# Transposed attention: row sums as a column of the value products, exponentials in the score ring's PSUM banks, maximum read from PSUM

## The edit

The values are computed with the exponentials as the stationary operand and the context, widened by a column of ones and one of zeros, as the moving one, so that they stand as queries by features with the row sum in column 256. They are read by ScalarE into `vn`, and transposed back by TensorE in an item ("V") of the ring before the output products. The row sums on GpSimd, the product that folded them, and the low half of the diagonal are gone. The maximum is read from PSUM, beside ScalarE's copy to `prob`; the shifted scores are written into the three score banks, exponentiated there, and split from there. The order of the items of the ring changes.

```diff
-        if j in (2, 3) and p >= 2:
-            out.append(("O", 2 * (p - 2) + j - 2, 0))
-        if p % 2 and j in (4, 6):
-            out.append(("X", (p + 1) // 2, (j - 4) // 2))
+        if j == 1 and p >= 2:
+            out.append(("V", p - 2, 0))
+        if j in (2, 3) and p in (1, 2, 4, 7):
+            out.append(("X", {1: 1, 2: 2, 4: 3, 7: 4}[p], j - 2))
+        if j in (4, 5) and p >= 3 and p % 2:
+            out.append(("O", 2 * (p - 2) + j - 4, 0))
...
-        if p % 2 and p < PAIRS - 1 and j in (3, 4):
-            return [("Q", (p + 1) // 2, j - 3)]
+        if p % 2 and p < PAIRS - 1 and j in (2, 3):
+            return [("Q", (p + 1) // 2, j - 2)]
+        if p % 2 == 0 and p >= 2 and j in (5, 6):
+            return [("O", 2 * (p - 2) + j - 5, 0)]
...
+    def score_bank(p, j):
+        return (2 * NG * p + j) % BANKS
+    def exp_bank(p, j):
+        return (2 * NG * p + NG + j) % BANKS
...
         def read_scores(p, j):
             act.wait_ge(score_mm, NG * p + j + 1)
+            if j >= 1:
+                act.wait_ge(max_done, (NG - 1) * p + j)
             if p >= 1:
-                act.wait_ge(prob_low, NG * (p - 1) + j + 1)
-                act.wait_ge(part_ready, part_at(p - 1, max(j, 1)))
+                act.wait_ge(shifted, NG * (p - 1) + j + 1)
...
         def raise_scores(p, j):
-            s = prob[0:rows(j), GROUPS[j][0]:GROUPS[j][-1] + 1]
-            act.activation(s, s, ACT.Exp, scale=ATT_SCALE).then_inc(raised, 1)
+            e = pS[0:rows(j), exp_bank(p, j), 0:len(GROUPS[j]) * COLS]
+            act.activation(e, e, ACT.Exp, scale=ATT_SCALE).then_inc(raised, 1)
...
         def running_max(p, j):
-            dve.wait_ge(score_read, NG * p + j + 1)
-            new = prob[0:rows(j), GROUPS[j][0]:GROUPS[j][-1] + 1]
+            dve.wait_ge(score_mm, NG * p + j + 1)
+            new = pS[0:rows(j), score_bank(p, j), 0:len(GROUPS[j]) * COLS].rearrange("p (c n) -> p c n", n=COLS)
...
         def make_shift(p):
-            for t in range(2):
-                last = dve.scalar_tensor_tensor(out=diag[1][:, t], in0=ident[:], scalar=mx[:, t:t + 1],
-                                                in1=diag[0][:, t].bitcast(F32), op0=ALU.mult, op1=ALU.subtract)
...
         def shift_scores(p, j):
+            if j < BANKS:
+                dve.wait_ge(score_read, NG * p + NG - BANKS + j + 1)
+            else:
+                dve.wait_ge(prob_low, NG * p + j - BANKS + 1)
-            dve.tensor_tensor(s, s, shift[0:rows(j)].unsqueeze(1).broadcast_to([rows(j), n, COLS]), ALU.subtract)\
+            dve.tensor_tensor(e, s, shift[0:rows(j)].unsqueeze(1).broadcast_to([rows(j), n, COLS]), ALU.subtract)\
...
         def probs_low(p, j):
-            dve.tensor_tensor(pT[1][0:rows(j), which], prob[0:rows(j), which], pT[0][0:rows(j), which].bitcast(F32),
+            dve.tensor_tensor(pT[1][0:rows(j), which], e, pT[0][0:rows(j), which].bitcast(F32), ALU.subtract)\
...
         def scores(p, j):
+            if j >= BANKS:
+                pe.wait_ge(score_read, NG * p + j - BANKS + 1)
...
             else:
-                pe.wait_ge(score_read, n - BANKS + 1)
+                pe.wait_ge(prob_low, NG * (p - 1) + NG - BANKS + j + 1)
...
         def value_group(p, j):
             if j == 0 and p >= 1:
-                pe.wait_ge(value_low, p)
+                pe.wait_ge(value_read, p)
-                for ch in range(DC):
-                    pe.matmul(values[ch], l[0], m[0], start=(kt == 0), stop=False)
-                    pe.matmul(values[ch], l[0], m[1], start=False, stop=False)
-                    last = pe.matmul(values[ch], l[1], m[0], start=False, stop=(kt == CT - 1))
+                for t in range(2):
+                    pe.matmul(values[t], l[0], c[0], start=(kt == 0), stop=False)
+                    pe.matmul(values[t], l[1], c[0], start=False, stop=False)
+                    last = pe.matmul(values[t], l[0], c[1], start=False, stop=(kt == CT - 1))
...
+            elif kind == "V":
+                pe.wait_ge(value_read, a + 1)
+                for t in range(2):
+                    for ch in range(DC):
+                        last = pe.transpose(to[:, ch, t * P:(t + 1) * P], vn[:, t, ch * P:(ch + 1) * P], ident[:])
             else:
-                pe.wait_ge(value_low, a // 2 + 1)
+                pe.wait_ge(bank_free, place[("V", a // 2, 0)] + 1)
...
                 if p >= 1:
                     value_group(p - 1, j)
+                if j == 0:
+                    turn_max(p)
                 if j == 1:
-                    turn_max(p)
-                if j == 2:
                     spread_shift(p)
```

More of the change, by code:

```diff
@@ L208, in gpsimd @@
             pool.tensor_tensor(wl[:, m], w[:, m], wh[:, m].bitcast(F32), ALU.subtract).then_inc(wl_pool, 1)
-        for m in (keep["cTh"][0], keep["cTl"][0]):
-            pool.memset(m[:, :, CTX:CPAD].bitcast(F32), 0.0).then_inc(pad_set, 1)
-        pool.wait_ge(pad_set, 2)
+        pool.memset(keep["cNh"][0][:, :, D:D + 1].bitcast(F32), 1.0).then_inc(pad_set, 1)
+        pool.memset(keep["cNh"][0][:, :, D + 1:D + 2].bitcast(F32), 0.0).then_inc(pad_set, 1)
+        pool.memset(keep["cNl"][0][:, :, D:D + 2].bitcast(F32), 0.0).then_inc(pad_set, 1)
+        pool.wait_ge(pad_set, 3)
         pool.wait_ge(ld_bout, 16)
@@ L613, in most_at @@
     def most_at(p):
-        return 3 * p + 1
+        return 2 * p + 1
     def diag_at(p):
-        return 3 * p + 2
-    def rinv_at(p):
-        return 3 * p + 3
+        return 2 * p + 2
     def turn_at(p):
-        return 3 * p + 1
+        return 2 * p + 1
     def shift_at(p):
[L626 to L635, removed]
+        return 2 * p + 2
     def rows(j):
@@ L677, in stage_attention @@
     top = st.sb("top", [P, COLS])
[L678 to L681, removed]
+    diag = st.sb("diag", [P, 2, P])
+    ones = st.sb("ones", [P, P])
+    vn = st.sb("vn", [P, 2, D + 2])
     mx = st.sb("mx", [P, 2])
     rinv = st.sb("rinv", [P, TPB])
-    one = st.sb("one", [P, 1])
     stats = st.sb("stats", [P, TILES, 6])
@@ L689, in stage_attention @@
     pS, pA, pR = keep["pQ"], keep["pA"], keep["pR"]
-    values = [pA[:, 0:COLS], pR[:, 0, 0:COLS]]
+    values = [pA[:, 0:D + 2], pR[:, 0, 0:D + 2]]
     turned = pS[:, 3, 0:COLS].rearrange("p (t n) -> p t n", n=P)
     shift = pS[:, 3, COLS:2 * COLS]
-    sums = pS[:, 3, 0:2]
     gru = keep["gru"]
@@ L702, in stage_attention @@
     bank_full, bank_high, bank_free = st.sem("bank_full"), st.sem("bank_high"), st.sem("bank_free")
[L703 to L707, removed]
+    score_mm, score_read, max_done, row_dve, row_mm, shifted = (
+        st.sem(n) for n in ("score_mm", "score_read", "max_done", "row_dve", "row_mm", "shifted"))
+    raised, prob_high, prob_low = (st.sem(n) for n in ("raised", "prob_high", "prob_low"))
+    value_mm, value_read, rinv_ready, x3_ready = (st.sem(n) for n in ("value_mm", "value_read", "rinv_ready", "x3_ready"))
     filled, ld_key, ld_bq = st.sem("filled"), st.sem("ld_key"), st.sem("ld_bq")
@@ L749, in half @@
             return (xT if a <= BATCH else xT1)[which][:, i], bank
+        if kind == "V":
+            return vT[which][:].rearrange("p c n -> p (c n)"), bank
         return qT[which][:, i], bank
@@ L758, in wait_overwrite @@
             eng.wait_ge(bank_full, place[("Q", a - 1, DC - 1)] + 1)
+        elif kind == "V" and a >= 1:
+            eng.wait_ge(bank_full, place[("O", 2 * a - 1, 0)] + 1)
         elif kind == "Q":
@@ L781, in gpsimd, with sum_columns @@
         pool.wait_ge(gru["gates"], 3 * BATCH * UNITS)
-        pool.memset(onesr[:].bitcast(F32), 1.0).then_inc(filled, 1)
-        pool.memset(one[:], 1.0).then_inc(filled, 1)
+        pool.memset(ones[:], 1.0).then_inc(filled, 1)
         pool.memset(key[:], 0.0).then_inc(filled, 1)
+        def sum_columns():
+            wait_recurrence(pool)
+            pool.memset(cNh[1][:, :, D:D + 1].bitcast(F32), 1.0).then_inc(filled, 1)
+            pool.memset(cNh[1][:, :, D + 1:D + 2].bitcast(F32), 0.0).then_inc(filled, 1)
+            pool.memset(cNl[1][:, :, D:D + 2].bitcast(F32), 0.0).then_inc(filled, 1)
         def roots(n, a, e):
@@ L801, in piece_low @@
             pool.tensor_tensor(lo, raw(i % RAW), hi.bitcast(F32), ALU.subtract).then_inc(piece_lo, 1)
-        def add_up(p, j):
-            pool.wait_ge(raised, NG * p + j + 1)
-            new = prob[0:rows(j), GROUPS[j][0]:GROUPS[j][-1] + 1]
[L807 to L821, removed]
+        sum_columns()
         for p in range(PAIRS):
+            if p == 2:
+                roots(1, 2 * TPB, TILES)
             for i in early_pieces(p):
                 piece_low(i)
-            if p == 2:
-                roots(1, 2 * TPB, TILES)
             if p in (4, 6):
                 new_roots(p // 2 - 2)
[L830 to L837, removed]
+            for i in late_pieces(p):
                 piece_low(i)
@@ L847, in high, with read_values @@
             act.activation(to, bank, ACT.Copy).then_inc(bank_high, 1)
```

(177 more changed lines are left out.)

19 lines of the change are left out of this document (8 added, 11 removed).

## What the kernel has to compute

```python
def _L0_xattn_ref(x, context, Wq, Wk, Wv):
    q = jnp.einsum('bsd,ed->bse', x, Wq)
    k = jnp.einsum('btd,ed->bte', context, Wk)
    v = jnp.einsum('btd,ed->bte', context, Wv)
    dots = jnp.einsum('bse,bte->bst', q, k) * Wq.shape[0] ** (-0.5)
    attn = jax.nn.softmax(dots, axis=-1)
    return jnp.einsum('bst,bte->bse', attn, v)
...
x = x + _L0_xattn_ref(_layernorm(x, axis=-1), ctx_1024, L0_xattn_Wq, L0_xattn_Wk, L0_xattn_Wv)
```

## The kernel as it stood

| what | us |
|---|---|
| time, median of 3 runs (lowest, highest) | 465.51 (465.25, 466.52) |
| profiled execution, its own time | 467.56 |
| profiled execution, span | 465.8 |
| PE busy | 402.2 (86%) |
| DVE busy | 359.4 (77%) |
| ACT busy | 266.6 (57%) |
| POOL busy | 301.9 (65%) |
| row-sum additions on POOL, L814 and L810 | 59.6 and 10.4 |
| low halves of the exponentials on DVE, L1024 | 67.6 |
| shifts on DVE, L1017 | 34.5 |
| maximum on DVE, L992 | 27.5 |
| exponentials on ACT, L878 | 33.2 |

### Its profile

The page is one execution under the profiler, slowest core; times in us unless marked ns, Lnnn a source line. Parts: engine busy times, 40 slices in busy tenths (PEclk is TensorE's granted clock), DMA queues, the critical chain, the costliest instruction groups (busy, mean ns, idle before and its releaser), DMA issues.

```text
span 465.8 us, 8139 instructions
## 1 busy us (share of the span) xinstructions
PE 402.2 (86%) x2680; PEld 371.4 (80%) x2680; DVE 359.4 (77%) x1117; ACT 266.6 (57%) x567; POOL 301.9 (65%) x265
## 2 busy tenths in 40 slices
PE   6999999994968939979489698594899999999887
PEld 5888888984968929879489697593887899899876
DVE  4787968878796785867947858679359699989997
ACT  3886594545474454563823745336036698777753
POOL 1799998638396494483962955508002775989994
PEclk9999999995999978989869899798799999899999
DMA  7601321011402113022031120000000000000111
GB/s 247 218 2 42 76 68 30 10 62 44 120 23 75 27 45 117 2 55 70 23 93 46 46 78 1 0 1 0 1 1 24 1 1 1 13 24 25 34 36 56
DMA packets 19993, 21.39 MB, mean 46 GB/s; under 512 B 3180, under 2 KB 16624, under 8 KB 19952
## 3 DMA queue, kind: packets, MB, share of 16 engines
q1 hardware_dynamic: 18832, 19.96, 14.7%
q10 hardware_dynamic: 1120, 0.92, 0.6%
HBM read 18.78 MB, written 2.10 MB: 45 GB/s over the span
## 4 chain that ended last, share of the span: by engine, by line
PE 59%; DVE 21%; POOL 10%; issue 6%; ACT 3%; DMA 1%; SPq 0%; DVEq 0%; ACTq 0%; POOLq 0%
PE keep_pQ L75 9%; DVE att_pTl L1024 9%; PE keep_pQ L77 9%; PE keep_pQ L76 9%; POOL ffn_prod L1421 8%; DVE att_prob L1017 3%; PE context_pR L533 2%; PE context_pA L533 2%; PE context_pR L75 2%; POOL ffn_near L1489 2%; PE context_pR L76 2%; PE context_pR L77 2%; PE ffn_pK L1970 1%; PE context_pA L1193 1%; PE context_pA L1194 1%
## 5 line engine op out<-in xcount | busy, mean ns | idle before, releaser
L1024 DVE TENSOR_TENSOR att_pTl<-att_prob,att_pTh 128x512 fp32r<-128x512 f32 (+1 forms) x56 | 67.6, 1224 | 5.3 <-ACT att_pTh L886 5.3
L878 ACT ACTIVATE att_prob<-att_prob 128x512 f32<-128x512 f32 (+1 forms) x56 | 33.2, 597 | 57.1 <-DVE att_prob L1017 56.7
L814 POOL TENSOR_TENSOR att_part<-att_part,att_prob 128x512 f32<-128x512 f32 (+1 forms) x40 | 59.6, 1490 | 5.6 <-ACT att_prob L878 3.3
L871 ACT ACTIVATE att_prob<-keep_pQ 128x512 f32<-128x512 f32 (+1 forms) x56 | 31.2, 564 | 54.8 <-PE keep_pQ L77 54.2
L1421 POOL TENSOR_TENSOR ffn_prod<-ffn_first,ffn_near 128x1024 f32<-128x1024 f32 (+1 forms) x29 | 54.2, 1887 | 2.1 <-DVE ffn_first L1847 2.1
L992 DVE TENSOR_TENSOR att_most<-att_most,att_prob 128x512 f32<-128x512 f32 (+1 forms) x40 | 27.5, 688 | 31.6 <-ACT att_prob L871 31.4
L810 POOL TENSOR_TENSOR att_part<-att_prob 128x512 f32<-128x512 f32 x8 | 10.4, 1298 | 63.4 <-ACT att_prob L878 63.4
L75 PE MATMUL keep_pQ<-keep_qT0h,context_cTh 128*128 128x256 f32 (+1 forms) x104 | 32.2, 310 | 10.8 <-ACT att_prob L871 7.1
L75 PE MATMUL context_pR<-keep_WvTh,att_vTh 128*128 128x256 f32 x32 | 11.7, 365 | 32.8 <-DVE att_vTl L976 32.8
L75 PE MATMUL keep_pQ<-keep_qT0h,att_cTh 128*128 128x256 f32 (+1 forms) x104 | 32.6, 313 | 7.3 <-issue 7.3
L1017 DVE TENSOR_TENSOR att_prob<-att_prob,keep_pQ 128x512 f32<-128x512 f32 (+1 forms) x56 | 34.5, 640 | 4.8 <-PE keep_pQ L1166 4.8
(11 more groups left out here) (359 smaller groups left out, 1494.9 us busy)
## 6 DMA issues: line engine op xcount, KB each, us to landing
keep_raw<-in_ctxT SPq DMA_DIRECT2D x24, 256.0 KB, 2.6
keep_raw<-in_ctx SPq DMA_DIRECT2D x24, 256.0 KB, 2.8
out<-keep_x SPq DMA_DIRECT2D x16, 128.0 KB, 1.7
keep_x<-in_x SPq DMA_DIRECT2D x3, 512.0 KB, 10.0
gru_wout<-in_W_out SPq DMA_DIRECT2D x1, 512.0 KB, 8.1
keep_raw<-in_fWq SPq DMA_DIRECT2D x2, 256.0 KB
keep_raw<-in_ctxT SPq DMA_DIRECT2D x8, 32.5 KB, 3.4
keep_raw<-in_ctx SPq DMA_DIRECT2D x4, 65.0 KB
```

The lines of the kernel that those rows point to most:

```text
L814: pool.tensor_tensor(acc, acc, new, ALU.add).then_inc(part_ready, 1)
L871: act.activation(prob[0:rows(j), GROUPS[j][0]:GROUPS[j][-1] + 1].rearrange("p c n -> p (c n)"), pS[0:rows(j), (NG * p + j) % BANKS, 0:n * ...
L878: act.activation(s, s, ACT.Exp, scale=ATT_SCALE).then_inc(raised, 1)
L1024: dve.tensor_tensor(pT[1][0:rows(j), which], prob[0:rows(j), which], pT[0][0:rows(j), which].bitcast(F32), ALU.subtract).then_inc(prob_low, 1)
```

## On the chip

The edit saved 2.4% of the run time.

The changed kernel takes 454.44 us (median of four runs, 453.73 to 455.93) against 465.91 us before in the same session, a ratio of 0.976 (95% interval 0.973 to 0.979). The profiled execution spans 453.5 us against 465.8.

The account below looks back on a forecast made before the run. VectorE was taken as the loop's slow part. Fifth low half 9.5 us, scores 9.1, items 1.5 and 3.7 make 23.8, taken as 26; seven periods save 35 us, the last pair 3: 427 us, range 411 to 447.

Parts of the forecast that it names:

- VectorE's late values hold TensorE back: Main loop: TensorE idles before output products until VectorE's low half; without GpSimd's 70 us of additions it takes near 0.7 us.
- The output products no longer wait: Main loop: output products move a pair later, so they no longer wait for fresh values.
- The stall of 8.16 us: TensorE's idle time before the output products in the pair shown before the change, until VectorE wrote the values' low half.
- Filling three banks takes 3 us: Start of a pair's softmax, counted from the shift: filling the three score banks takes about 3 us.
- Each further group takes 1.35 us: Softmax after three banks: VectorE 0.68 + 0.68, ScalarE twice 0.63 a group; fifth low half ends near 9.5 us.
- The period falls from 31 to 26 us: Pair loop: 23.8 us summed, 26 taken with context pieces and half-clock stretches; seven periods save about 5 us each, 35 us.
- The last pair saves another 3 us: End of the kernel: the last pair's low halves save another 3 us beyond the seven periods.
- The way to slower: Low halves stay 1.25 us behind context splits, fifth ends at 13 us, scores at half pace: 481 us; slower 0.06.
- The 33.3 us a pair: Period on the slower way: 13 us, 16.6 us of half-pace scores and 3.7 us; 2.2 us more a pair.
- the 1.5 us of other items: TensorE's items in the new period, counted between 9.1 us of scores and 3.7 us of value groups and turned maximum.

## Review

### Why the prediction was right about the low half and wrong about the overlap

The forecast was 427 us with a range from 411 to 447; the changed kernel took 454.4, which is 11.5 us faster and not 38.

The main cause of the small gain is the order in which VectorE and ScalarE issue the softmax of a pair. In the changed kernel shift j+2 is issued behind low half j, and exponential j+1 ahead of high half j (groups counted from 0). From the fourth group on, when every shift needs a bank that a low half must free, low half, shift, exponential and high half run one after the other, 2.45 us a group. In the kernel before, shift 3 stood between low halves 0 and 1; the change put each shift from the fourth on one low half later. With the shift moved back right behind the low half that frees its bank, and nothing else altered, the kernel took 425.7 us; with ScalarE's high half moved ahead of the next exponential instead, 423.0. The lockstep thus cost 29 to 31 us of the change's gain.

- *VectorE's late values hold TensorE back, and the low half of 1.25 us falls to 0.7 once GpSimd's additions are gone.* Right. The low half fell from 1.22 to 0.65 us on average. In the kernel before, with the row-sum additions alone cut down to one column (its row sums are left out), it fell to 0.72 us and the kernel to 440.0 us. The Trainium skill, in "SBUF — State Buffer", section "Who interferes with whom", has a VectorE instruction with two SBUF inputs contend with a GpSimd instruction that reads SBUF, and one with at most one SBUF input, outside the two-port modes, not. By that rule the low half is slow and the shift is not; the trace agrees (1.22 us against 0.64 with the additions, 0.72 against 0.64 without).
- *The output products no longer wait.* Right in the main loop: their 32.8 us fell to 1.9. The reason given, that they move a pair later, misreads the diff: they stay in the stage of the same pair's scores and values, two score groups later in one stage and among the value groups in the next. The stall of 8.16 us that it read was one of the long ones: in the trace of before, stalls of 7 to 8.5 us alternate with others near 3.7, 52.4 us in all.
- *Filling three banks takes 3 us.* Right: the first low half ended 3.1 us behind the first shift.
- *Each further group takes 1.35 us, so the fifth low half ends near 9.5 us.* This step failed. It added up each engine's work for a group, as if no instruction stood behind another that waits for the other engine. (The sum is off too: 3 us and four further groups of 1.35 us make 8.4 us.) In the changed kernel the fourth shift is issued behind the second low half, and in the trace it does not pass it by: the shift started at 160.48 us, its bank being free near 159.6. A group took 2.45 us and the fifth low half ended 11.5 us behind the first shift. The Trainium skill says in "PSUM — Partial Sum Buffer", section "Engine vs sequencer instructions", that the queues of ScalarE, VectorE and GpSimd are strict FIFO. The trace agrees: exponential 3 starts at 161.20 us and high half 2, whose input was ready near 159.3, only behind it at 161.70. With the shift moved back the group takes 1.3 us and the fifth low half ends at 8.4 us.
- *The period falls from 31 to 26 us.* It fell from 30.6 to 28.7 us ((295.3 - 94.4) / 7, from the first and last maximum in the trace), because TensorE again stood still, for 2.3 to 3.7 us before most pairs' scores, and behind most of these waits ran for a stretch at 0.21 us a matmul. With the shift moved back it is 25.0 us.
- *The last pair saves another 3 us.* It did not. From the last maximum to the end the kernel took 154.9 us before and 158.2 after, since the value read on ScalarE stands behind the same chain and TensorE waited 6.9 us for it; with the shift moved back the tail takes 154.3 us and that wait is 2.7. (Some 1.5 us of the tail, an estimate from 12 matmuls at 0.12 us, are there only because the change puts the maximum one value group earlier.)
- *The way to slower: low halves stay at 1.25 us and the fifth ends at 13 us.* A late fifth low half is what came, at 11.5 us, but through the order of the queues and not through slow low halves. It took away most of the gain and not all. The 33.3 us a pair of that way also left out the 1.5 us of other items that the forecast counted.

The forecast of 427 us lies near the 425.7 us of the kernel with the shift moved back, in part by luck: there seven periods save 39 us and not 35, and the end behind the last maximum 0.6 and not 3. Of the 40 us that this kernel gains, the additions account for 25.6 when they are removed alone. How the rest divides between the transposed values, the single diagonal and the later output products was not tried.

### What to carry to other kernels

When a ring of buffers is passed between two engines with in-order queues, write down both issue orders and follow one group through them; the sum of each engine's work is a bound that holds only if no instruction stands behind another that waits for the other engine. A trace shows lockstep as two idle times that name each other, here 39.8 us of VectorE for ScalarE and 58.7 us of ScalarE for VectorE, at a moderate load of both. One of the two is not enough: before the change ScalarE stood idle 57.1 us for the shift, but VectorE only 5.3 us for the high half. With the shift moved back they were 31.4 and 9.9 us. Here turning the order of one queue was enough.

### What the runs showed of the hardware

The stall costs more than its length. Between the changed kernel and the one with the shift moved back behind the low half that frees its bank, TensorE's waits differ by 21.5 us and its busy time, for the same 2680 matmuls, by another 8.7. Of these, 7.5 us fall in the attention, where the mean granted clock was 0.91 in the changed kernel and 0.96 in the other. A wait is followed by matmuls that start 0.21 us apart in place of 0.12, but not always at once and not always at all: in the changed kernel it was so from the start behind a wait of 3.69 us (at 167.96 us), from about the eleventh matmul on behind one of 3.70 us (279.09), from about the fifth behind one of 2.33 us (252.51), and not behind one of 2.30 us (195.93).

In the kernel before, beside GpSimd's additions, the shift with one operand in PSUM took at most 0.689 us over all 56 of its instructions, and the low half with both in SBUF 1.22 us on average. With the additions cut down to one column, and GpSimd still splitting the context, single low halves took up to 1.484 us at a median of 0.693. In the changed kernel, where the low half has one operand in PSUM, it took at most 0.693 us over all 56; GpSimd ran beside few of these, but a short one (65x256, at 138.27 us) that lay wholly beside a context split took 0.42 us, as did one without (0.41).
